# Perceiver block on one core: the last four feed-forward chunks with their up products in a row and their down products tile by tile

### What does this kernel compute?

```python
x = x + cross_attention(layernorm(x), ctx_1024)      # top 32 of 512 keys for each token
x = x + wave_attention(layernorm(x))
...
def _L0_ffn_ref(x, W1, b1, W2, b2):                  # x: 16 x 64 tokens, 512 features; hidden width 2048
    h = jnp.einsum('bsd,fd->bsf', x, _ternary(W1)) + b1
    h = jax.nn.gelu(h, approximate=False)
    out = jnp.einsum('bsf,df->bsd', h, _ternary(W2)) + b2
    return out
x = x + _L0_ffn_ref(_layernorm(x, axis=-1), L0_ffn_W1, ...)
```

### Which lines change?

The last four steps (n = 28 to 31, named LAST and up, all in the second half) get slots of their own: gx_hi and gx_lo for the two parts of the Gelu's result and w2x for the down weights, four slots each, in a region of SBUF whose earlier contents are no longer used there. For these steps VectorE and GpSimd no longer wait for down_used. TensorE issues the up products of steps 29, 30 and 31 one after the other. Then it computes the down products by token tile: tile 4 with steps 28 to 30, tile 5 with steps 28 to 30, tile 4 with step 31, tile 5 with step 31, tile 6 with steps 28 to 31, tile 7 with steps 28 to 31. The number of matmuls is the same. down_tile waits for w2s_ok and g_lo_ok ahead of each pair of matmuls, where down waits for them once for eight.

```diff
--- before.py
+++ after.py
@@ -36,6 +36,7 @@
 ROUND = 12582912.0
 NC = G // P
 CT = NC + 1
+LAST = 2 * FC - 4
 
 
 def perceiver_kernel(nc, x, ctx, wq, wk, wv, woT, bo, wgT, bg, freq, damp, phase, coup, woutT, bout, w1T, w2T, b2,
@@ -116,12 +117,13 @@
 
 
         sb("edge_high", [P, 104])
-        (ctxr,), (wgraw,), (wk_lo, wgq_lo), (conv, qfT), (wst,) = region(
+        (ctxr,), (wgraw,), (wk_lo, wgq_lo), (conv, qfT), (wst,), (w2x, gx_hi, gx_lo) = region(
             [("ctxr", [P, 4, SC, D], F32)],
             [("wgraw", [P, 4, DC, D], F32)],
             [("wk_lo", [P, DC, D], F32R), ("wgq_lo", [P, DC, D], F32R)],
             [("conv", [P, NT, D], F32), ("qfT", [P, DC, B * T], F32)],
-            [("wst", [P, 4, FF], F32)])
+            [("wst", [P, 4, FF], F32)],
+            [("w2x", [P, 4, D], F32R), ("gx_hi", [P, 4, D], F32R), ("gx_lo", [P, 4, D], F32R)])
         (ctx2,), \
             (xn6, targ, tdec, habs, cpr, wpar, wtmp, cpl, tpos), \
             (wgraw2, wv_hi, wv_lo), (wst2,), (_, woutraw, toe_hi, toe_lo), (wave_hi, wave_lo) = region(
@@ -287,6 +289,15 @@
 
             return 4 + t if t < 4 else t - 2
 
+        def g_parts(n):
+
+            m = n - LAST
+            return (gx_hi[:, m, :], gx_lo[:, m, :]) if m >= 0 else (g_hi[:, n % 2, :], g_lo[:, n % 2, :])
+
+        def w2_chunk(n):
+
+            return w2x[:, n - LAST, :] if n >= LAST else w2s[:, n % 2, :]
+
         def first_xn(t):
 
             return xn6[:, t, :] if t < NT - 2 else xn[:, t - NT + 2, :]
@@ -501,9 +512,9 @@
                 c = n % FC
                 pool.tensor_scalar(w1s[:, n % 2, :, :], w1t[:, :, c * P:c * P + P], 1.0, 0.0, ALU.mult,
                                    ALU.add).then_inc(w1s_ok, 1)
-                if n >= 2:
+                if 2 <= n < LAST:
                     pool.wait_ge(down_used, n - 1)
-                pool.tensor_scalar(w2s[:, n % 2, :], w2t[:, c, :], 1.0, 0.0, ALU.mult, ALU.add).then_inc(w2s_ok, 1)
+                pool.tensor_scalar(w2_chunk(n), w2t[:, c, :], 1.0, 0.0, ALU.mult, ALU.add).then_inc(w2s_ok, 1)
 
             ffn_weights(0)
             ffn_weights(1)
@@ -1240,12 +1251,12 @@
                     xt_lo_part(2 * NT + r, r, bank[2 + r % 2])
             for n in range(2 * FC):
                 dve.wait_ge(gelu_ok, n + 1)
-                if n >= 2:
+                if 2 <= n < LAST:
                     dve.wait_ge(down_used, n - 1)
-                dve.tensor_copy(g_hi[:, n % 2, :], g32[:, n % 2, :]).then_inc(g_hi_ok, 1)
+                hi, lo = g_parts(n)
+                dve.tensor_copy(hi, g32[:, n % 2, :]).then_inc(g_hi_ok, 1)
                 dve.wait_ge(g_hi_ok, n + 1)
-                dve.tensor_tensor(g_lo[:, n % 2, :], g32[:, n % 2, :], f(g_hi[:, n % 2, :]),
-                                  ALU.subtract).then_inc(g_lo_ok, 1)
+                dve.tensor_tensor(lo, g32[:, n % 2, :], f(hi), ALU.subtract).then_inc(g_lo_ok, 1)
                 if n < 2:
                     xt_lo_part(2 * NT + 6 + n, 6 + n, bank[2 + n % 2])
                 for t in range(0, 4) if n == FC else range(4, NT) if n == 2 * FC - 1 else ():
@@ -1665,27 +1676,42 @@
                     to = bank[down_bank(t)][:, :]
                     pe.matmul(to, g_lo[:, n % 2, token(k)], w2s[:, n % 2, :], start=(c == 0), stop=False)
                     ins = pe.matmul(to, g_hi[:, n % 2, token(k)], w2s[:, n % 2, :], start=False, stop=(c == FC - 1))
+                    if k == 3:
+                        ins.then_inc(down_used, 1)
+
+            def down_tile(t, ns):
+
+                for n in ns:
+                    hi, lo = g_parts(n)
+                    pe.wait_ge(w2s_ok, n + 1)
+                    pe.wait_ge(g_lo_ok, n + 1)
+                    to = bank[down_bank(t)][:, :]
+                    pe.matmul(to, lo[:, token(t - 4)], w2_chunk(n), start=False, stop=False)
+                    ins = pe.matmul(to, hi[:, token(t - 4)], w2_chunk(n), start=False, stop=(n == 2 * FC - 1))
                     if n == 2 * FC - 1:
                         ins.then_inc(last_down, 1)
-                    elif k == 3:
-                        ins.then_inc(down_used, 1)
-
-            for n in range(2 * FC + 1):
-                if n < 2 * FC:
-                    pe.wait_ge(w1s_ok, n + 1)
-                    pe.wait_ge(xt_lo_ok, 2 * NT + 4 if n < FC else 3 * NT)
-                    if n >= 2:
-                        pe.wait_ge(gelu_ok, n - 1)
-                    for d in range(DC):
-                        pe.matmul(bank[n % 2][:, :], w1s[:, n % 2, d, :], xt_lo[:, d, half(n // FC)], start=(d == 0),
-                                  stop=False)
-                        ins = pe.matmul(bank[n % 2][:, :], w1s[:, n % 2, d, :], xt_hi[:, d, half(n // FC)],
-                                        start=False, stop=(d == DC - 1))
-                    ins.then_inc(up_ps, 1)
-                    if n < 2:
-                        turn3(6 + n)
-                if n:
+
+            for n in range(2 * FC):
+                pe.wait_ge(w1s_ok, n + 1)
+                pe.wait_ge(xt_lo_ok, 2 * NT + 4 if n < FC else 3 * NT)
+                if n >= 2:
+                    pe.wait_ge(gelu_ok, n - 1)
+                for d in range(DC):
+                    pe.matmul(bank[n % 2][:, :], w1s[:, n % 2, d, :], xt_lo[:, d, half(n // FC)], start=(d == 0),
+                              stop=False)
+                    ins = pe.matmul(bank[n % 2][:, :], w1s[:, n % 2, d, :], xt_hi[:, d, half(n // FC)],
+                                    start=False, stop=(d == DC - 1))
+                ins.then_inc(up_ps, 1)
+                if n < 2:
+                    turn3(6 + n)
+                if 1 <= n <= LAST:
                     down(n - 1)
+            down_tile(4, range(LAST, 2 * FC - 1))
+            down_tile(5, range(LAST, 2 * FC - 1))
+            down_tile(4, (2 * FC - 1,))
+            down_tile(5, (2 * FC - 1,))
+            down_tile(6, range(LAST, 2 * FC))
+            down_tile(7, range(LAST, 2 * FC))
 
 
 # ---- launch: one core; the host only lays the arrays out ----
```

### Where does the old version spend its time?

How to read it: one execution, slowest core, us unless ns; L and a number is a source line. 1 busy time by engine, 2 the same in 40 slices (tenths; PEclk the granted TensorE clock), 3 DMA queues, 4 the chain that set the end, 5 groups by cost and what they waited for, 6 DMA issues and landing times.

```text
span 433.6 us, 5447 instructions
## 1 busy us (share of the span) xinstructions
PE 416.1 (96%) x1917; PEld 298.6 (69%) x1917; DVE 273.6 (63%) x548; ACT 194.2 (45%) x285; POOL 111.5 (26%) x163
## 2 busy tenths in 40 slices
PE   6999998997999999989999999999999999999996
PEld 2587634354554555568888888887888888888884
DVE  3988666677888898669998445558743333533334
ACT  2695383644553465438885455426431111111110
POOL 3500350000000002010009503252256633333330
PEclk9999999999999999999999999999999999999999
DMA  7998999796877855225647000000000000200002
GB/s 210 425 379 254 311 268 336 208 258 211 240 184 238 288 202 168 97 98 193 221 168 192 3 25 2 0 0 2 0 0 2 0 0 2 97 2 1 2 0 97
DMA packets 60122, 58.34 MB, mean 135 GB/s; under 512 B 39488, under 2 KB 39488, under 8 KB 59072
## 3 DMA queue, kind: packets, MB, share of 16 engines
q1 hardware_dynamic: 58512, 54.86, 39.6%
q10 hardware_dynamic: 1584, 3.15, 2.0%
HBM read 55.88 MB, written 2.11 MB: 134 GB/s over the span
## 4 chain that ended last, share of the span: by engine, by line
PE 87%; DVE 6%; issue 3%; ACT 2%; DMA 1%; POOL 0%; DVEq 0%; ACTq 0%; SPq 0%
PE bank L1265 12%; PE bank L1266 11%; PE bank L1267 11%; PE bank L1682 7%; PE bank L1680 7%; PE bank L1666 6%; PE bank L1667 6%; PE bank L1458 6%; PE bank L1472 5%; PE bank L1272 4%; PE bank L1280 4%; PE bank L1379 3%; PE bank L1441 3%; DVE mt L1094 1%; PE bank L1636 1%
## 5 line engine op out<-in xcount | busy, mean ns | idle before, releaser
L816 ACT ACTIVATE g<-bank,b1c 128x512 f32<-128x512 f32 x32 | 22.0, 689 | 89.8 <-PE bank L1682 89.8
L1245 DVE CAST g_hi<-g 128x512 fp32r<-128x512 f32 x32 | 13.9, 434 | 72.6 <-ACT g L816 72.5
L459 POOL TENSOR_TENSOR ln_rs<-ln_ve,neg_half 128x1 f32<-128x1 f32 x24 | 14.8, 619 | 141.6 <-DVE ln_ve L845 141.2
L1666 PE MATMUL bank<-w2s,g_lo 128*128 128x512 f32 x128 | 50.0, 391 | 0.2 <-DVE g_lo L1247 0.2
L1680 PE MATMUL bank<-xt_lo,w1s 128*128 128x512 f32 x128 | 50.0, 391 | 0.0
L1682 PE MATMUL bank<-xt_hi,w1s 128*128 128x512 f32 x128 | 49.8, 389 | 0.0
L1667 PE MATMUL bank<-w2s,g_hi 128*128 128x512 f32 x128 | 49.8, 389 | 0.0
L506 POOL TENSOR_SCALAR w2s<-w2t 128x512 fp32r<-128x512 int8 x32 | 19.8, 620 | 63.8 <-PE bank L1667 63.8
L526 ACT ACTIVATE xn<-resid,ln_nb,ln_rs 128x512 f32<-128x512 f32 x24 | 19.3, 813 | 27.2 <-POOL ln_nb L461 27.2
L1458 PE MATMUL bank<-mt,qT 128*64 128x512 f32 x128 | 31.0, 605 | 0.0
L1666 PEld LDWEIGHTS bank<-w2s,g_lo 128*128 128x128 f32 x128 | 24.0, 188 | 5.6 <-issue 0.6
(11 more groups left out here) (238 smaller groups left out, 982.5 us busy)
## 6 DMA issues: line engine op xcount, KB each, us to landing
ctx<-ctx SPq DMA_DIRECT2D x10, 1024.0 KB, 8.3
ctxr<-ctx SPq DMA_DIRECT2D x32, 256.0 KB, 4.6
ctxr<-ctx SPq DMA_DIRECT2D x6, 1024.0 KB, 8.1
wab<-w1T SPq DMA_DIRECT2D x4, 1024.0 KB, 10.6
wgraw<-wgT SPq DMA_DIRECT2D x4, 1024.0 KB, 5.3
wst<-w1T SPq DMA_DIRECT2D x4, 1024.0 KB, 4.8
wst<-w2T SPq DMA_DIRECT2D x4, 1024.0 KB, 5.3
wab_late<-w2T ACTq DMA_DIRECT2D x3, 1024.0 KB, 12.2
```

Source lines behind the costliest of these rows:

```text
L1666: pe.matmul(to, g_lo[:, n % 2, token(k)], w2s[:, n % 2, :], start=(c == 0), stop=False)
```

### How fast was the old version?

| | before |
|---|---|
| median of 3 executions | 434.29 us (434.23 to 435.08) |
| profiled execution, its own time | 435.38 us |
| its span in the profile | 433.6 us |
| TensorE (PE) busy | 416.1 us, 96% |
| VectorE (DVE) busy | 273.6 us, 63% |
| ScalarE (ACT) busy | 194.2 us, 45% |
| GpSimd (POOL) busy | 111.5 us, 26% |
| L1680, L1682 (up) MATMUL, mean | 391 and 389 ns, x128 each |
| L1666, L1667 (down) MATMUL, mean | 391 and 389 ns, x128 each |
| L816 (Gelu), L1245 (g_hi), L1247 (g_lo), mean | 689, 434 and 693 ns, x32 each |
| L506 (w2s), L502 (w1s), mean | 620 and 632 ns, x32 each |
| L1257 (bank + residual), mean | 681 ns, x8 |
| stores of a tile (L413), issue to landing | 2.0 to 2.2 us, 256 KB each |

### Did it help?

New time over old: 0.9977, so close to no change.

| | before | after |
|---|---|---|
| median of the timed executions, same chip | 434.40 us | 433.75 us |
| ratio after/before | | 0.9977 (95% interval 0.9970 to 0.9985) |
| profiled execution, its own time | 435.38 us | 433.05 us |
| its span in the profile | 433.6 us | 431.2 us |
| start of the Gelu of step 27 | 411.22 us | 409.98 us |

The kernel became faster by 0.23% (0.15 to 0.30%), which is 1.0 us (0.65 to 1.3) by the ratio; the two medians alone differ by 0.65 us. One of the 13 executions of the kernel after took 472.77 us at a granted clock of 0.853 and counts in the median, but not in the ratio.

What follows compares the result with a forecast made beforehand. TensorE was taken to bound the feed-forward, a stop and VectorE's queued additions the end. Stop and additions (0.92 us in all) and a store perhaps 0.1 us sooner summed to about 0.95 us less: 433.35 us, range 432.9 to 434.1.

Steps and rivals of the forecast that it cites:

- The forecast of over 0.2%: Whole kernel: faster by over 0.2% had chance 0.55, within 0.2% 0.40, slower 0.05.
- The stop behind the last up product: TensorE before the last eight down matmuls: the 0.40 us stop and the slower restart go, 0.5 us gained.
- What had to be covered: From the last up product through Gelu and split: about 2.05 us, covered by twelve down matmuls taking 2.7 us.
- Additions that no longer queue: VectorE's last four additions: the last starts at 429.37 instead of 430.29, 0.92 us in all, stop included.
- The last store: End of the kernel: issued alone instead of as fourth of four in 2.12 us, it may land 0.1 us sooner.
- The added waits ahead of each pair of matmuls: TensorE's last down products: if 14 new boundaries cost 0.14 us each, 2.0 us lost, 435.3 us; slower had chance 0.05.
- Nothing ahead of step 28 moves: Everything before the last four steps: claimed to keep its timing, with no gain or loss there.

### Why was the prediction right?

The prediction was 433.35 us, 0.95 us less than before, as the sum of a stop of TensorE that goes, additions that no longer queue, and a store that lands a little sooner. The kernel became faster by 1.0 us (ratio 0.9977, 0.9970 to 0.9985; medians 434.40 and 433.75 us). The forecast of over 0.2% fits the measured 0.23%, but the interval of 0.15 to 0.30% doesn't settle it. The main cause is the new order of TensorE's last 32 down matmuls and three up products. In the profiles it shortens the stretch from the start of the Gelu of step 27 (the last step but four, ahead of all that the change moves on TensorE) to the end of the last addition to the residual from 19.75 to 18.82 us, and what follows it by about 0.17 us: 1.1 us in all. A second comparison of the same kernels gave 0.9973 (0.9962 to 0.9983), which is 1.2 us.

- **The stop behind the last up product, 0.5 us forecast: right.** Before, only eight down matmuls stood between the last up product and those that need its Gelu, and TensorE stopped for 0.40 us; then seven starts took 1.69 us instead of 1.59. With the up products in a row, but the down products still step by step over all four tiles, the stretch measured 19.25 and 19.26 us in two profiles, 0.49 to 0.50 us under before. The ratio of the times was 0.9987 (0.9978 to 0.9996) in one comparison and 0.9998 (0.9989 to 1.0006), which shows no gain, in another; the size rests on the traces.
- **What had to be covered, 2.05 us forecast: too small, without effect on the sum.** From the end of the last up product's slot to the restart of TensorE lie 2.22 us; the forecast took the end of that product from the chain of waits (425.70 us), while the matmul behind it starts at 425.53 us in the timeline, and TensorE restarts at 427.75 us. With 2.05 us and eight matmuls at 0.227 us the stop would have been 0.23 us; it was 0.40 us. The twelve matmuls in between give 2.7 us, which is enough either way. In a kernel where only four matmuls stood there, the stop was 1.31 us (2.22 - 0.91), and the stretch grew to 20.28 us although its tiles finished far apart.
- **Additions that no longer queue, 0.92 us together with the stop: right, 0.93 us.** VectorE needs 0.60 us from one addition to the next, and with all four tiles finishing 0.45 us apart, as with the up products in a row and the down products step by step, its last addition starts 0.48 us behind the end of the last matmul. In the changed kernel tile 6 and tile 7 finish 1.8 us apart, and it starts 0.03 us behind. That is worth 19.25 - 18.82 = 0.43 us. With additions of half the columns (0.43 us each; the kernel then leaves the others out) in the step-by-step order, the last one also started 0.03 us behind the last matmul, which shows that it was their length against the distance of the tiles.
- **The last store, 0.1 us forecast: about 0.17 us in the traces.** From the end of the last addition to the end of the span lie 2.56 to 2.63 us in the four profiles whose four additions stand in a row, the kernel before among them, and 2.40 to 2.46 us in the three whose last tile finishes far behind the others; the spans are given to 0.1 us. Before, the stores are issued 0.60 us apart and the data of a tile take about 0.65 us (256 KB at 404 to 408 GB/s, without a pause), so the last one queues behind the others; now it is alone. The additions of half the columns show the queue from the other side: the last addition ended 0.69 us sooner, and the span only 0.28 us, so that 2.97 us lie between the two. So tiles that finish far apart spare the stores a queue as well, which faster additions would not.
- **The added waits ahead of each pair of matmuls, the strongest way to slower (2.0 us): they cost nothing that shows.** With the slots and the waits of the change, but TensorE's order as before, the stretch was 19.74 us against 19.75 and the ratio 1.0006 (0.9997 to 1.0015). In the changed kernel matmuls start every 0.23 us across all pairs of waits. The forecast priced 14 new boundaries; the last four steps have 16 pairs where four places had waits before, which makes 12.
- **"Nothing ahead of step 28 moves": nearly.** VectorE's rounding of the Gelu of step 27, and those of 28 and 29, took 0.81 us instead of 0.43 us, as GpSimd's copies of the weights moved and met them. All of it stayed under TensorE's work.

The profiled executions suggest a gain of 2.4 us (433.6 and 431.2 us of span). The 1.24 us of it that lie ahead of the Gelu of step 27 can't be put down to the change. The first 24 matmuls took 13.48 us in the one and 12.43 us in the other, and two profiled executions of one and the same kernel, that with the up products in a row and the down products step by step, gave 12.92 and 12.25 us. They run at half pace at first (0.85 us from start to start, later 0.43 us), and the first at full pace starts at 10.24 us before and 8.28 us after, and at 9.09 and 7.71 us in those two executions.

### What carries over to other kernels?

At the end of a matmul stage look for two things: how much independent work stands behind the last product whose result still has to go through other engines, and how fast the output tiles finish against the time that the engine behind TensorE needs for one. Order the last products so that the tail of one or two tiles is kept back for the end: it covers the first and spaces out the second, with the same number of matmuls. Compare the distance of the tiles with the time of one store, too. Measure such a term on a stretch that starts at a fixed event near it, as a gain of half a microsecond can drown in what the start of the kernel varies by.

### What did the hardware show that was not expected?

VectorE's rounding of the Gelu (128x512, float32 to fp32r, in SBUF) took 0.81 us instead of 0.43 us when it met GpSimd's copy of the down weights. The timeline of the changed kernel, 409 to 432 us:

```profile
414.24 0.62 POOL L517 TENSOR_SCALAR w2x<-w2t 128x512 fp32r<-128x512 int8 x1
...
414.33 0.81 DVE L1257 CAST gx_hi<-g 128x512 fp32r<-128x512 f32 x1 [2.09 <-ACT g L827]
...
419.77 0.43 DVE L1257 CAST gx_hi<-g 128x512 fp32r<-128x512 f32 x1 [0.27 <-ACT g L827]
```

The rounding began 0.09 us behind the copy and ended at 415.14, 0.28 us behind the copy's end (414.86); that of 419.77, with GpSimd idle, took 0.43 us. Before, the copy of a step waited for the down product that freed its slot, started at 413.08 or one step of 3.63 us later or earlier, and did not meet the rounding in these steps:

```profile
411.94 0.43 DVE L1245 CAST g_hi<-g 128x512 fp32r<-128x512 f32 x1 [2.47 <-ACT g L816]
...
413.08 0.62 POOL L506 TENSOR_SCALAR w2s<-w2t 128x512 fp32r<-128x512 int8 x1 [2.42 <-PE bank L1667]
```

Without that wait the copies moved to right behind w1s and met it three times (steps 27 to 29), at 0.38 us each; the kernel with the slots of the change, but TensorE's order as before, shows the same three. The kernel before has one such meeting as well, at the start of the feed-forward and with the copy into w1s:

```profile
314.63 0.62 POOL L502 TENSOR_SCALAR w1s<-w1t 128x512 fp32r<-128x512 int8 x1
314.87 0.66 DVE L1245 CAST g_hi<-g 128x512 fp32r<-128x512 f32 x1 [0.59 <-ACT g L816]
```

This rounding began 0.24 us behind the copy, took 0.66 us, and again ended 0.28 us behind the copy's end (315.25). So its length follows the end of the copy. The Trainium skill, "SBUF — State Buffer", section "SBUF: two separate sides", says that VectorE, in an operation that uses its second pair of ports, and GpSimd take a shared pair as an exclusive lock, for a whole instruction. If the rounding is such an operation, it waits for the copy by that rule; the trace agrees in that it ended only after the copy had. A rounding that began to work only at the copy's end would end 0.43 us behind it and not 0.28 us, and as the spans of GpSimd are rough in a profile, no run here shows where the rest comes from. Here the longer rounding cost nothing, as the stretch of that kernel with the slots and the old order is 19.74 us against 19.75. Taking a wait away can move one engine's work into the way of another's.
